# A transformer layer on one core: filler matmuls, a memset, two bias passes and the feed-forward weight load are moved

## The chip, the cores and the metric

The kernel runs on one core of one Trainium2 chip. The metric is the device time of one execution in microseconds, as the median of several runs. Engines are named as the profile names them: PE (TensorE matmul), PEld (its weight loads), DVE (VectorE), ACT (ScalarE), POOL (GpSimd) and SP (SyncE, which here only issues transfers).

## The reference, cut to what is computed

One layer over `x` of 2 x 1024 tokens and 256 features, in float32, with 16 heads of 16 features and a feed-forward width of 1024:

```python
xn = modulate(layernorm(x), *split(t_emb @ wt_attn + bt_attn))
q, k, v = heads(xn @ wq + bq), heads(xn @ wk + bk), heads(xn @ wv + bv)
attn = softmax(q @ k.T / sqrt(16))
x = x + (attn @ v) @ wo + bo
xn = modulate(layernorm(x), *split(t_emb @ wt_ffn + bt_ffn))
x = x + gelu(xn @ w1 + b1) @ w2 + b2
```

## The kernel before

The heads are worked through in 16 pairs; four pairs make a block (a batch and half of the features). A pair has 8 steps of 128 keys, so the middle of the kernel is one loop of steps `s` from -13 to 127, and every engine has its own hand-ordered program for that loop; semaphores tie them together. In a step PE makes score tiles twice: four "M" tiles (`score_max`, L820), whose row maxima DVE takes (L1111), 13 steps ahead of use, and four "E" tiles (`score_exp`, L831), whose exponentials ACT takes (L941), two steps ahead. Then PE weighs the values (`weigh_values`, L847). Some steps also carry side work: projections, the output projection "O" (L779), transposes "N" (L787).

**The head of the kernel** (first 36 us) normalises x and makes the first projections. PE begins with filler matmuls on a tile of zeros (`zero_sums`, L686), transposes a few vectors (L692), makes the modulation (L701: 16 matmuls of 2 columns), waits for seven small vectors that SP loads (`other_rows_in`, L708, issued at L459), transposes those (L709), transposes the normalised x (L724), runs two more fillers and starts the projections (L736). DVE fills one half of a row of ones in `stack` (`ones_row`, L1099), POOL the other half (L554); POOL and SP wait for both.

**The row maxima as data.** For the exponentials of pair p the maxima must stand as an extra row of `stack`. PE transposes them, ACT copies them (L932) and SP sends them by two small transfers (`store_max(p)`, L478, 4 KB each). PE waits for both before it makes the first E tile of the pair, at the top of step 8p - 2 (L873); nothing of that step or a later one can pass this wait.

**SP's order** in iteration p of its loop (L523): `store_max(p + 1)`, `spread_scales(p - 1)` (L512, L519), in iteration 9 the load of the feed-forward weights `w1` and `w2` (L530, two transfers of 1 MB), `move_output(p)` (L500, L504), and `load_head(p + 4)` (L415, six transfers), which waits for the pair's parts. All of these stand in one queue, SP's. POOL waits for the weights (L657), splits them into two parts each (L637, L639), and between the two splits inverts the sums of pair 9 (`invert`, L615).

**The bias on the attention output** is added by ACT in two halves per block (`add_bias`, L987), at the steps of the table `BIASED`.

Of the kernel before, what the change touches and what calls it, by code (L numbers as in the profile page):

```python
# [7 lines left out]
ACT = mybir.ActivationFunctionType  # L8
# [3 lines left out]
P = 128  # L12
# [10 lines left out]
def layer_program(nc, x, cond, ln1_w, ln1_b, ln2_w, ln2_b, wq, bq, wk, bk, wv, bv, wo, bo,  # L23
# [31 lines left out]
    with ExitStack() as ctx:  # L55
# [154 lines left out]
        spread(91, 1, pieces(*[("N", tg, c) for tg in (0, 1) for c in range(DC)]))  # L210
        MOMENTS = (77, 78, 79, 80, 81, 82, 83, 84)

        BIASED = {46: (0, 0), 47: (0, 1), 72: (1, 0), 73: (1, 1), 108: (2, 0), 109: (2, 1)}
        early_hidden = [("H", 0, f) for f in range(3)]
        for f in range(3):
            spread(STEPS - LEAD + 1 + 2 * f, 1, pieces(early_hidden[f]))
# [237 lines left out]
        @block.sync  # L454
        def _(sp):

            def load_rows(rows, at, vec, landed):
                r = vec.rearrange("(r k) -> r k", k=P)
                sp.dma_start(rows[at:at + r.shape[0], :], r).then_inc(landed, 16)  # L459

            for at, vec in ((LN_W[0], ln1_w), (LN_B[0], ln1_b), (BT[0], bt_attn)):
                load_rows(first_rows, at, vec, first_rows_in)
            load_x(sp, 1)
            for dst, src in ((wq_sb, wq), (wk_sb, wk)):
                sp.dma_start(dst[:, :, :], src.rearrange("(c k) n -> k c n", k=P)).then_inc(wqk_in, 16)
            for at, vec in ((LN_W[1], ln2_w), (LN_B[1], ln2_b), (BT[1], bt_ffn), (BQ, bq), (BK, bk),
                            (B1, b1), (BV, bv)):
                load_rows(other_rows, at - NFIRST, vec, other_rows_in)
            sp.dma_start(wv_sb[:, :, :], wv.rearrange("(c k) n -> k c n", k=P)).then_inc(wv_in, 16)
            load_x(sp, 2)  # L470
            load_x(sp, 3)
            sp.dma_start(wt_sb[:, 1, :, :], wt_ffn.rearrange("(c k) n -> k c n", k=P)).then_inc(wt_in[1], 16)

            def store_max(p):
                sp.wait_ge(*finished(("turn", p, 0)))
                for h in range(2):
                    row = ROWS * h + KS
                    sp.dma_start(stack[row:row + 1, 2 * (p % SLOTS), :].bitcast(F32),  # L478
                                 neg_max_t[TB * h:TB * h + TB, p % 2, :].bitcast(F32)).then_inc(max_row_in[p % 2], 16)

            sp.wait_ge(ones_made, 2)

            sp.wait_ge(full_split, 2)
            for h in range(2):
                load_head(sp, 0, h, HALVES[0])

            sp.wait_ge(full_split, 4)
            load_head(sp, 0, 0, HALVES[1])
            sp.wait_ge(*loaded(0))
            for p in range(1, SLOTS):  # L490
                for h in range(2):
                    load_head(sp, p, h)
            for dst, src in ((bo_all, bo), (b2_all, b2)):
                sp.dma_start(dst[:, :], src.partition_broadcast(P)).then_inc(bo_in, 16)
            sp.dma_start(wo_sb[:, :, :], wo.rearrange("(c k) n -> k c n", k=P)).then_inc(wo_in, 16)
            def move_output(p):

                b, c, head = pair_of(p)
                sp.wait_ge(out_t_ready, p + 1)
                sp.dma_start(sums_sb[:, p % 2, :], out_t[HD::32, :]).then_inc(sums_moved, 16)  # L500
                for j in range(4):
                    half, h = divmod(j, 2)
                    p0 = HD * (head + h)
                    sp.dma_start(attn_of[b][p0:p0 + HD, c, half * 512:(half + 1) * 512],  # L504
                                 out_t[32 * j:32 * j + HD, :]).then_inc(values_moved, 16)

            def spread_scales(p):

                _, _, head = pair_of(p)
                block = p // PER_BLOCK  # L510
                sp.wait_ge(rsum_ready, p + 1)
                sp.dma_start(sums_dram[p].rearrange("a h (n e) -> (a h n) e", e=16), rsum[:, p % 2, :]).then_inc(rsum_stored, 16)  # L512
                sp.wait_ge(rsum_stored, 16 * (p + 1))
                if block >= 2:

                    sp.wait_ge(attn_scaled, 2 * (block - 1))
                for h in range(2):
                    p0 = HD * (head + h)
                    sp.dma_start(scales[p0:p0 + HD, block % 2, :].rearrange("p (a t) -> p a t", a=2),  # L519
                                 sums_dram[p, :, h, :].partition_broadcast(HD)).then_inc(scales_in, 16)  # L520

            store_max(0)
            for p in range(PAIRS - 1):  # L523
                store_max(p + 1)
                if p:
                    spread_scales(p - 1)
                if p + SLOTS == 13:

                    for dst, src in ((w1_sb, w1), (w2_sb, w2)):
                        sp.dma_start(dst[:, :, :], src.rearrange("(c k) n -> k c n", k=P)).then_inc(w12_in, 16)  # L530
                move_output(p)
                if p + SLOTS < PAIRS:

                    sp.wait_ge(pv_step, TB * (p + 1))
                    sp.wait_ge(full_split, full_index[block_items((p + SLOTS) // PER_BLOCK)[-1]] + 1)
                    for h in range(2):
                        load_head(sp, p + SLOTS, h)
            spread_scales(PAIRS - 2)
            move_output(PAIRS - 1)
            spread_scales(PAIRS - 1)  # L540
            for t in range(0, NT, 2):
                sp.wait_ge(*finished(("Y", t // 4, t % 4 + 1)))
                sp.dma_start(out_tiles[:, t:t + 2, :], x_sb[:, t:t + 2, :]).then_inc(out_stored, 16)
            sp.wait_ge(out_stored, 16 * NT // 2)

        @block.gpsimd
        def _(pool):
# [62 lines left out]
            def invert(p):  # L610

                pool.wait_ge(sums_moved, 16 * (p + 1))
                if p >= 2:
                    pool.wait_ge(rsum_stored, 16 * (p - 1))
                nc.gpsimd.tensor_tensor(rsum[:, p % 2, :], sums_sb[:, p % 2, :], minus_one[:, :], ALU.pow).then_inc(rsum_ready, 1)  # L615
# [40 lines left out]
            invert(8)  # L656
            pool.wait_ge(w12_in, 32)  # L657
            split_raw(w1_high[:, :, :], w1_low[:, :, :], w1_sb[:, :, :], w_high_made, w_split)
            invert(9)
            split_raw(w2_high[:, :, :], w2_low[:, :, :], w2_sb[:, :, :], w_high_made, w_split, 4)  # L660
            root2(0)
            pool.wait_ge(rstd2_ready, 1)
            for t in range(TB):
# [17 lines left out]
        def _(pe):  # L681

            def zero_sums(times, n=512):

                for _ in range(times):
# [5 lines left out]
            pe.wait_ge(first_rows_in, 16 * 4)  # L691
            nc.tensor.transpose(psum[:, 4, 0:NFIRST], first_rows,  # L692
                                ident[0:NFIRST, 0:NFIRST]).then_inc(cols_psum, 1)
            zero_sums(1)
            pe.wait_ge(cols_ready, 1)

            def modulation(which):
# [198 lines left out]
        def _(act):  # L896
# [57 lines left out]
            for item in closed_in(head_work, "scalar"):  # L954
                if item == ("T", 0, 1):
                    deviation(1)
                if item == ("Q", 0, 0):
                    act.wait_ge(cols_ready, 2)
                if item == ("V", 0, 0):
                    deviation(2)  # L960
                    act.wait_ge(v_ones_made, 1)
                if item == ("V", 1, 1):
                    deviation(3)
                if item == ("V", 1, 0):

                    act.wait_ge(ones_made, 2)
                    act.wait_ge(full_split, 4)
                    load_head(act, 0, 1, HALVES[1])
                if item == ("Q", 1, 0):

                    nc.scalar.activation(std[:, NT:NT + 1], eps_col[:, 0:1], ACT.Exp)
                read_bank(item)
# [7 lines left out]
                    act.wait_ge(values_moved, 64 * p)  # L980
                nc.scalar.copy(out_t[:, :], psum[:, bank["S", p], :]).then_inc(out_t_ready, 1)  # L981

            def add_bias(block, half):
                b, c = divmod(block, DC)
                act.wait_ge(attn_scaled, 2 * block + half + 1)
                tokens = slice(half * 512, (half + 1) * 512)
                nc.scalar.activation(attn_of[b][:, c, tokens], attn_of[b][:, c, tokens], ACT.Identity,  # L987
                                     bias=cols[:, BV + c:BV + c + 1]).then_inc(attn_ready, 1)

            for s in range(-LEAD, STEPS):  # L990
                step, done = s + AHEAD, 0
# [14 lines left out]
                for item in closed_in(side_work[s], "scalar"):  # L1006
                    read_bank(item)
                if s in BIASED:
                    add_bias(*BIASED[s])

            take_sums(PAIRS - 1)
            for f in range(FC):
                gelu(0, f)
            for half in range(2):
                add_bias(PAIRS // PER_BLOCK - 1, half)
            for f in range(FC):
                gelu(1, f)
            for tg in (2, 3):
# [7 lines left out]
        def _(dve):  # L1026
            nc.vector.memset(eps_col[:, :], EPS).then_inc(stats_step, 1)
            nc.vector.memset(out_t[:, :], 0.0).then_inc(zeros_made, 1)

            def moments(tg):  # L1030
                dve.wait_ge(x_in[tg], 16)
# [64 lines left out]
            for item in block_items(0)[:2]:  # L1096
                split(item)
            deviations(2)
            ones_row(nc.vector, 0)  # L1099
            for item in block_items(0)[2:]:  # L1100
                split(item)
            moments(3)
            variances(3)
            deviations(3)
            modulation(1)

# [115 lines left out]
```

## Time and profile before

| | |
|---|---|
| median of 3 runs | 498.9 us (498.33 to 499.72) |
| the profiled execution, its own time | 498.9 us |
| its span, first to last instruction | 497.1 us |
| busy PE / DVE / ACT / POOL | 487.5 / 394.9 / 339.7 / 164.1 us |
| mean granted TensorE clock | 0.993 of full speed |

The profile is of one execution. Its own time is 1.8 us longer than its span; times of day below are microseconds from the start of the span. A row of the timeline gives start, duration, engine, line, operation, output and inputs, shape and how many instructions were merged into the row; in brackets stands how long the engine had been idle before it and what released it. The ends of matmuls are modelled, so rows of PE may overlap a little.

### The profile page before, as it was taken

What the parts mean: (1) busy time and instruction counts of PE and PEld (TensorE: products, weight loads), DVE (VectorE), ACT (ScalarE), POOL (GpSimd) and SP (SyncE); (2) the same over time, 40 slices, a digit from 0 to 9 for tenths busy, and PEclk for the clock granted to TensorE, in tenths of its full rate; (3) what the DMA queues carried; (4) which work ended last, traced back from release to release, by engine and by line L of the source; (5) the groups of instructions that cost most, each with busy time, mean ns of one, the idle gap of its engine ahead of it and who ended that gap; (6) DMA issues with size and microseconds to landing.
All of it is one profiled execution on the core that took longest, in us unless ns stands there. A gap on an engine that the chain in (4) does not pass through costs nothing.

```text
span 497.1 us, 9020 instructions
## 1 busy us (share of the span) xinstructions
PE 487.5 (98%) x3388; PEld 252.6 (51%) x3388; DVE 394.9 (79%) x726; ACT 339.7 (68%) x636; POOL 164.1 (33%) x149
## 2 busy tenths in 40 slices
PE   7999999999999999999999999999999999999997
PEld 4665663333333333333333433443333389898987
DVE  4677899999999999999998999999980064917271
ACT  1446358989888889898896678989898860323040
POOL 3088450012022582120272399823020600182000
PEclk8899999999999999999999999999999999999999
DMA  8149500053252450532505822451000010101011
GB/s 264 54 73 131 95 1 2 8 82 45 44 77 38 62 75 20 82 42 47 79 21 78 225 32 33 57 75 22 16 13 15 20 24 0 44 1 43 9 35 44
DMA packets 20559, 26.43 MB, mean 53 GB/s; under 512 B 8226, under 2 KB 14916, under 8 KB 20036
## 3 DMA queue, kind: packets, MB, share of 16 engines
q1 hardware_dynamic: 19564, 24.61, 28.2%
q10 hardware_dynamic: 952, 1.25, 1.0%
q8 instruction: 27, 0.44, 0.4%
q14 instruction: 16, 0.13, 0.1%
HBM read 8.67 MB, written 2.23 MB: 22 GB/s over the span
## 4 chain that ended last, share of the span: by engine, by line
PE 93%; DVE 3%; ACT 2%; DMA 1%; issue 1%; ACTq 0%
PE psum L847 25%; PE psum L820 23%; PE psum L812 22%; PE psum L831 12%; PE psum L779 3%; PE psum L736 3%; DVE neg_half L1111 2%; PE psum L755 1%; DMA attn<-in_L_cond_wt_attn 1%; PE psum L701 1%; PE psum L686 1%; PE psum L724 1%; PE psum L787 1%; ACT probs L941 1%; PE psum L770 1%
## 5 line engine op out<-in xcount | busy, mean ns | idle before, releaser
L1111 DVE TENSOR_REDUCE neg_half<-psum 128x1 f32<-128x512 f32 x512 | 312.8, 680 | 12.8 <-PE psum L820 11.5
L941 ACT ACTIVATE probs<-psum 128x512 f32<-128x512 f32 x512 | 271.8, 601 | 42.5 <-PE psum L831 38.8
L831 PE MATMUL psum<-stack 49*128 49x512 f32 x512 | 180.3, 452 | 0.4 <-ACT out_t L981 0.3
L820 PE MATMUL psum<-stack 48*128 48x512 f32 x512 | 173.0, 441 | 0.7 <-ACT probs L941 0.4
L847 PE MATMUL psum<-probs,v_sb 128*17 128x256 f32 (+1 forms) x1432 | 144.9, 477 | 0.2 <-ACT probs L941 0.2
L820 PEld LDWEIGHTS psum<-stack 48*128 48x128 f32 x512 | 77.6, 184 | 118.5 <-ACT probs L941 56.9
L615 POOL TENSOR_TENSOR wk_sb<-wq_sb,minus_one 128x16 f32<-128x16 f32 x15 | 43.6, 2905 | 163.7 <-DMA wq_sb<-out_t 163.7
L831 PEld LDWEIGHTS psum<-stack 49*128 49x128 f32 x512 | 78.2, 184 | 22.5 <-ACT probs L941 18.7
L949 ACT ACTIVATE hid_full<-psum,cols 128x512 f32<-128x512 f32 x32 | 21.6, 690 | 55.2 <-PE psum L812 54.7
L812 PE MATMUL psum<-xn_of,w_high 128*128 128x512 f32 x160 | 51.4, 402 | 0.8 <-ACT xn_of L915 0.8
L847 PEld LDWEIGHTS psum<-probs,v_sb 128*17 128x17 f32 x1432 | 23.7, 95 | 54.9 <-ACT probs L941 27.7
L812 PE MATMUL psum<-w_high,stack 128*128 128x256 f32 x256 | 47.1, 284 | 0.0
L1166 DVE CAST stack<-hid_full 128x512 fp32r<-128x512 f32 x32 | 13.5, 422 | 37.1 <-ACT hid_full L949 37.1
L812 PEld LDWEIGHTS psum<-w_high,stack 128*128 128x128 f32 x256 | 40.3, 192 | 0.2
L812 PE MATMUL psum<-w_low,stack 128*128 128x256 f32 x128 | 36.2, 283 | 0.0
L812 PEld LDWEIGHTS psum<-xn_of,w_high 128*128 128x128 f32 x160 | 28.9, 188 | 10.2 <-issue 2.8
L812 PE MATMUL psum<-xn_of,w_low 128*128 128x512 f32 x80 | 31.6, 395 | 0.0
L1132 DVE TENSOR_TENSOR x_sb<-psum,x_sb 128x256 f32<-128x256 f32 x16 | 5.9, 420 | 27.4 <-PE psum L812 27.4
L812 PEld LDWEIGHTS psum<-w_low,stack 128*128 128x128 f32 x128 | 24.6, 192 | 0.2
L1168 DVE TENSOR_TENSOR stack<-hid_full,stack 128x512 fp32r<-128x512 f32 x32 | 22.2, 693 | 1.1
L426 POOL TENSOR_SCALAR attn<-x_sb,mean_var,rstd 128x256 f32<-128x256 f32 x8 | 10.1, 1269 | 21.5 <-DVE stack L422 21.5
L812 PEld LDWEIGHTS psum<-xn_of,w_low 128*128 128x128 f32 x80 | 15.0, 187 | 3.7
(93 smaller groups left out, 344.9 us busy)
## 6 DMA issues: line engine op xcount, KB each, us to landing
stack<-parts SPq DMA_DIRECT2D x90, 128.0 KB, 4.4
attn<-out_t SPq DMA_DIRECT2D x64, 32.0 KB, 2.0
scales<-sums_dram SPq DMA_DIRECT2D x32, 64.0 KB, 2.1
w_sb<-in_L_cond_w SPq DMA_DIRECT2D x2, 1024.0 KB, 6.8
out_dram<-x_sb SPq DMA_DIRECT2D x8, 256.0 KB, 2.2
x_sb<-in_x SPq DMA_DIRECT2D x3, 512.0 KB, 7.3
stack<-parts SPq DMA_DIRECT2D x9, 64.0 KB, 2.5
x_sb<-in_x ACTq DMA_DIRECT2D x1, 512.0 KB, 3.4
```

The costliest lines, as they stand in the source:

```text
L615: nc.gpsimd.tensor_tensor(rsum[:, p % 2, :], sums_sb[:, p % 2, :], minus_one[:, :], ALU.pow).then_inc(rsum_ready, 1)
L736: mm = nc.tensor.matmul(to, (wq_sb if kind == "Q" else wk_sb)[:, piece, feats], xn_t[:, piece, tokens], start=(piece == 0), stop=(piece == ...
L779: last = nc.tensor.matmul(to[:, piece * D:(piece + 1) * D], attn_of[tg // 2][:, k, at:at + P], wo_sb[:, k, :], start=(k == 0), stop=(k == ...
L812: mm = nc.tensor.matmul(to, w[a], act[b], start=first and i == 0, stop=last and i == 2)
L820: nc.tensor.matmul(psum[:, bank["M", unit, side, h], :], stack_side(p, h, KS, 0)[:, qc * P:(qc + 1) * P], stack_side(p, h, KS, 1)[:, side ...
L831: nc.tensor.matmul(psum[:, bank["E", step, j], :], stack_side(p, h, KS + 1, 1)[:, kc * P:(kc + 1) * P], stack_side(p, h, KS + 1, 0)[:, hal ...
L847: last = nc.tensor.matmul(psum[32 * j:32 * j + VW, bank["S", p], queries], v_sb[:, b, kc, c * (H // DC) + head + j % 2, :], probs[:, step ...
L941: nc.scalar.activation(probs[:, step % PROBS, j, :], psum[:, bank["E", step, j], :], ACT.Exp, scale=SCALE).then_inc(act_done, 1)
L949: nc.scalar.activation(hid_full[:, n % 4, :], psum[:, bank["H", tg, f], :], ACT.Gelu, bias=cols[:, B1 + f:B1 + f + 1]).then_inc(hid_full_r ...
L1111: nc.vector.tensor_reduce(neg_half[:, p % 2, side, TB * h + qc:TB * h + qc + 1], psum[:, bank["M", unit, side, h], :], axis=AX_X, op=ALU.m ...
L1166: nc.vector.tensor_copy(hid_high[:, f, :], hid_full[:, n % 4, :]).then_inc(hid_high_ready, 1)
L1168: nc.vector.tensor_tensor(hid_low[:, f, :], hid_full[:, n % 4, :], hid_high[:, f, :], ALU.subtract).then_inc(hid_ready, 1)
```

## The change

Seven edits. (1) Three filler matmuls instead of one stand between the first transpose and the modulation on PE. (2) DVE fills its half of the row of ones as its third instruction, not after `deviations(2)`. (3) DVE makes `moments(3)` and `variances(3)` before the last two splits of block 0, not after. (4) ACT makes `deviation(3)` two reads earlier. (5) ACT waits for both halves of a block and adds the bias to them in one go. (6) POOL splits `w2` right after `w1` and inverts pair 9 after both. (7) SP issues the two weight loads at the end of iteration 8, right behind `load_head(12)` and ahead of `store_max(10)`.

```diff
-        BIASED = {46: (0, 0), 47: (0, 1), 72: (1, 0), 73: (1, 1), 108: (2, 0), 109: (2, 1)}
+        BIASED = {47: 0, 73: 1, 109: 2}
@@ SP, in the loop over p
-                if p + SLOTS == 13:
-                    for dst, src in ((w1_sb, w1), (w2_sb, w2)):
-                        sp.dma_start(dst[:, :, :], src.rearrange("(c k) n -> k c n", k=P)).then_inc(w12_in, 16)
                 move_output(p)
                 if p + SLOTS < PAIRS:
...
                     for h in range(2):
                         load_head(sp, p + SLOTS, h)
+                if p + SLOTS == 12:
+                    for dst, src in ((w1_sb, w1), (w2_sb, w2)):
+                        sp.dma_start(dst[:, :, :], src.rearrange("(c k) n -> k c n", k=P)).then_inc(w12_in, 16)
@@ POOL
             split_raw(w1_high[:, :, :], w1_low[:, :, :], w1_sb[:, :, :], w_high_made, w_split)
+            split_raw(w2_high[:, :, :], w2_low[:, :, :], w2_sb[:, :, :], w_high_made, w_split, 4)
             invert(9)
-            split_raw(w2_high[:, :, :], w2_low[:, :, :], w2_sb[:, :, :], w_high_made, w_split, 4)
@@ PE
-            zero_sums(1)
+            zero_sums(3)
@@ ACT
-                if item == ("V", 1, 1):
+                if item == ("V", 0, 1):
                     deviation(3)
...
-            def add_bias(block, half):
+            def add_bias(block):
                 b, c = divmod(block, DC)
-                act.wait_ge(attn_scaled, 2 * block + half + 1)
-                tokens = slice(half * 512, (half + 1) * 512)
-                nc.scalar.activation(attn_of[b][:, c, tokens], attn_of[b][:, c, tokens], ACT.Identity,
-                                     bias=cols[:, BV + c:BV + c + 1]).then_inc(attn_ready, 1)
+                act.wait_ge(attn_scaled, 2 * (block + 1))
+                for half in range(2):
+                    tokens = slice(half * 512, (half + 1) * 512)
+                    nc.scalar.activation(attn_of[b][:, c, tokens], attn_of[b][:, c, tokens], ACT.Identity,
+                                         bias=cols[:, BV + c:BV + c + 1]).then_inc(attn_ready, 1)
@@ DVE
             nc.vector.memset(out_t[:, :], 0.0).then_inc(zeros_made, 1)
+            ones_row(nc.vector, 0)
...
             deviations(2)
-            ones_row(nc.vector, 0)
+            moments(3)
+            variances(3)
             for item in block_items(0)[2:]:
                 split(item)
-            moments(3)
-            variances(3)
             deviations(3)
```

On SP's queue, around the end of iteration 8 and the start of iteration 9 (`w_sb<-in_L_cond_w` are the two weight loads, `stack<-neg_max_t` the two rows of maxima of pair 10, the `stack<-parts` rows ahead of them the end of pair 12's load):

```order
@@ -111,9 +111,9 @@
 L415 DMA stack<-parts 16x2x1024 x2
 L415 DMA stack<-parts 16x2048
+L537 DMA w_sb<-in_L_cond_w 128x2x1024
+L537 DMA w_sb<-in_L_cond_w 128x8x256
 L478 DMA stack<-neg_max_t 1x8x128 x2
 L512 DMA sums_dram<-wk_sb 128x16
 L519 DMA scales<-sums_dram 16x2x512 x2
-L530 DMA w_sb<-in_L_cond_w 128x2x1024
-L530 DMA w_sb<-in_L_cond_w 128x8x256
 L500 DMA wq_sb<-out_t 128x1x16
 L504 DMA attn<-out_t 16x512 x4
```

The two loads moved past five transfers: the two rows of maxima, the sums of pair 8 and their two spreads.

On PE, in the head, between the fillers at the start (`psum<-out_t`) and the modulation (L701):

```order
@@ -2,5 +2,5 @@
 L686 MATMUL psum<-out_t 128x512 x2
 L692 MATMUL psum<-ident,full 128x12
-L686 MATMUL psum<-out_t 128x512
+L686 MATMUL psum<-out_t 128x512 x3
 L701 MATMUL psum<-cols,attn 128x2 x8
 L709 MATMUL psum<-ident,full 128x22
```

Two more fillers stand ahead of the modulation; what follows is in the order that it had.

## Rows read from the trace of the kernel before

**Rows 1.** The page: the chain that ended last, share of the span by engine.

```profile
PE 93%; DVE 3%; ACT 2%; DMA 1%; issue 1%; ACTq 0%
```

**Rows 2.** Timeline of PE in the head: start, duration, engine, line, operation, tiles, count.

```profile
8.69 3.54 PE L701 MATMUL psum<-cols,attn 128*128 128x2 f32 x16 [2.25 <-DMA attn<-in_L_cond_wt_attn]
12.16 0.29 PE L709 MATMUL psum<-ident,full 22*128 22x22 f32 x1
12.39 1.97 PE L724 MATMUL psum<-ident,attn 128*128 128x128 f32 x8
14.15 2.47 PE L686 MATMUL psum<-out_t 128*128 128x512 f32 x4
16.45 1.02 PE L736 MATMUL psum<-xn_t,wq_sb 128*128 128x512 f32 x2
...
31.10 1.84 PE L701 MATMUL psum<-cols,attn 128*128 128x2 f32 x16
```

**Rows 3.** Stretches of the head: length, PE busy (count), granted clock, DMA share, GB/s.

```profile
6.50:8.50 2.00, 0.00 (x0) 1.00 0.97 335
8.50:15.30 6.80, 6.61 (x27) 0.50 0.90 307
15.30:18.00 2.70, 2.70 (x7) 1.00 0.00 2
```

**Rows 4.** Timeline of SP's queue around pair 10's row maxima.

```profile
261.37 5.23 SPq L415 DMA_DIRECT2D stack<-parts  x6
266.65 2.21 SPq L478 DMA_DIRECT2D stack<-neg_max_t  x2
...
272.37 0.94 SPq L530 DMA_DIRECT2D w_sb<-in_L_cond_w  x2
```

**Rows 5.** Timeline of PE: its first matmul in step 78.

```profile
271.16 0.50 PE L820 MATMUL psum<-stack 48*128 48x512 f32 x1
```

**Rows 6.** Waits, 268 to 272: waiter and releaser, total us, times, longest.

```profile
PEld psum L820 <- DMA stack<-neg_max_t: 0.3, 1, 0.3
```

**Rows 7.** Head: issues of the last small vector and of wv, and wv's us to landing.

```profile
5.31 0.33 SPq L459 DMA_DIRECT2D full<-in_L_cond_bv  x1
5.69 0.39 SPq L469 DMA_DIRECT2D wv_sb<-in_L_cond_wv  x1
...
wv_sb<-in_L_cond_wv SPq DMA_DIRECT2D x1, 256.0 KB, 6.3
```

**Rows 8.** Timeline of POOL and DVE: the two memsets, and DVE's first work in the head.

```profile
2.02 3.51 POOL L422 MEMSET stack<- 32x4096 f32 x1
...
5.42 0.17 DVE L1075 COPY cols<-psum 128x12 f32<-128x12 f32 x1 [4.01 <-PE psum L692]
...
7.90 1.38 DVE L426 TENSOR_SCALAR attn<-x_sb,mean_var,rstd 128x256 f32<-128x256 f32 x4
...
23.41 3.47 DVE L422 MEMSET stack<- 32x4096 f32 x1 [0.91 <-issue]
```

**Rows 9.** Timeline of POOL: first use of the weights, inversion of pair 9, normalising for N.

```profile
281.03 0.61 POOL L637 CAST w_high<-w_sb 128x512 fp32r<-128x512 f32 x1 [16.88 <-DMA w_sb<-in_L_cond_w]
...
288.68 2.91 POOL L615 TENSOR_TENSOR wk_sb<-wq_sb,minus_one 128x16 f32<-128x16 f32 x1
...
301.34 9.70 POOL L440 TENSOR_SCALAR xn_t<-x_sb,mean_var,rstd 128x256 f32<-128x256 f32 x8
```

**Rows 10.** DMA busy tenths, 266 to 282 in 40 slices of 0.4 us.

```profile
DMA  0695996112000002253929999999999999841159
```

**Rows 11.** Page: small output transfers, KB each, us to landing; timeline of the first N.

```profile
attn<-out_t SPq DMA_DIRECT2D x64, 32.0 KB, 2.0
...
311.02 0.60 PE L787 MATMUL psum<-ident,xn_t 128*128 128x128 f32 x4
```

**Rows 12.** Timeline of ACT (first half of block 0's bias) and of DVE there.

```profile
191.54 0.71 ACT L987 ACTIVATE attn<-attn,cols 128x512 f32<-128x512 f32 x1
...
182.37 13.24 DVE L1111 TENSOR_REDUCE neg_half<-psum 128x1 f32<-128x512 f32 x22
```

More of the change, by code:

```diff
@@ L1008, in _ @@
                 if s in BIASED:
-                    add_bias(*BIASED[s])
+                    add_bias(BIASED[s])
             take_sums(PAIRS - 1)
@@ L1013, in _ @@
                 gelu(0, f)
-            for half in range(2):
-                add_bias(PAIRS // PER_BLOCK - 1, half)
+            add_bias(PAIRS // PER_BLOCK - 1)
             for f in range(FC):
```

## The prediction

> **What bounds the kernel now.** I read the page first. The chain that ended last lies on PE for 93% of the span [rows 1]. So a microsecond that is taken from PE's program or put into it, almost anywhere, is one of the whole time, and an edit on another engine counts only where PE waits for it. Of the seven edits two touch such places: the fillers in the head, and the weight load ahead of the row maxima.
>
> In the head I followed PE's timeline. After its filler it stands idle for 2.25 us, until the modulation's weights arrive at 8.69, and from there to the projections at 16.45 it works without a gap [rows 2]. The granted clock was 1.00 while PE stood idle, fell to 0.50 (1.2 of 2.4 GHz) at about 8.5, and stayed there until 15.3 [rows 3]. At the low level the 16 matmuls of the modulation took 3.54 us; the same 16 took 1.84 us later, at the high level [rows 2]. That is the loss which more fillers could remove.
>
> In the middle I looked for the place where the moved load now stands. SP issues pair 12's load from 261.37, the two rows of maxima of pair 10 from 266.65 to 268.86, and the weights only at 272.37 [rows 4]. PE starts step 78 at 271.16 [rows 5]; the list of waits says that its weight load there waited 0.3 us for exactly those rows of maxima [rows 6]. So the rows arrive at 271.1 with nothing to spare: whatever delays them delays PE at once.
>
> **The change part by part. The fillers.** Two more fillers are four matmul instructions. At the high level a pair of 512 columns takes 1.02 us [rows 2], so four take at most 2.0 us, less where they overlap: PE is busy until 8.2 to 8.5 and not 6.45, and the clock should still be high at 8.69. The modulation then ends at about 8.69 + 1.84 = 10.5, not 12.2 [rows 2]. But the next instruction, L709, waits for the seven small vectors. The last of them is issued at 5.31, the next transfer of that queue, wv, at 5.69, and wv took 6.3 us to land [rows 7]: the vectors land between 5.31 + 6.3 = 11.6 and 5.69 + 6.3 = 12.0, an estimate. I take 11.85. So L709 starts at 11.85 and not at 12.16: 0.3 us are won, and 1.3 us of the 1.7 become a new wait. What comes behind it depends on the clock. If it falls again over this wait and the light work before it, the transposes and fillers take what they took (1.97 and 2.47 us) and the gain is 0.3 us. If it holds, they take about half for the transposes (1.0 us less) and about 0.7 us less for the fillers, of which a part already ran fast: Q starts near 14.7 to 14.8, and the gain is 1.8 us. PE had fallen after an idle stretch of 2.2 us; with 1.3 us idle and a modulation that did not lift the clock when it ran at the low level [rows 3], I take the first: -0.3, with -1.8 as the end.
>
> **The memset, the moments and the deviation.** DVE's memset takes 3.47 us [rows 8]. At its new place it falls into the 4.01 us in which DVE waits for PE's first transpose (1.41 to 5.42) [rows 8]: it ends at 4.9. At its old place it delayed two splits that only feed transfers, while PE went on with projections; PE gains nothing there. Cover gone, it costs: POOL fills its half from 2.02 for 3.51 us [rows 8], and no row shows the two at once. If DVE had to wait for POOL it would end at 5.5 + 3.5 = 9.0; its statistics and normalising, which now run from 5.42 to 9.28 [rows 8], would end at 12.9, and the transposes would start about 0.6 us late. I take 0, with +0.6 as the end. The Trainium skill bears on this bound (SBUF — State Buffer, section "Who interferes with whom"): a VectorE instruction with at most one SBUF input and outside its two-port modes does not contend with GpSimd. By it the term is 0; no row here shows the overlap. The earlier moments and deviation go into time in which DVE waits for ACT, so 0.
>
> **The weight load.** It moves from 272.37 to 266.65, 5.7 us earlier, and past five transfers. POOL had the weights at 281.03 [rows 9]; shifted alone that is 275.3. But pair 12's load still fills the transfer engines until about 268.8 (the first seven slices), and the weights kept them full for about 6 us, from 274 to 280 [rows 10]; started at 269 they end at 275, and POOL's wait ended 1.1 us after the traffic did, so 276.1. The maxima stand behind them in the same queue: they land with the weights or just after, 275.3 to 276.6, and I take 276.1. PE, which started at 271.16 [rows 5], stands still for 4.9 us (4.1 to 5.5). Behind PE's wait are all tiles of step 78 and later, and so DVE's maxima and ACT's exponentials: nobody works ahead. That queueing is what the rows show: the maxima are 4 KB each, were issued from 266.65, but reached PE at 271.1, 4.5 us later, with pair 12's load ahead of them, while small output transfers land in 2.0 us [rows 4, 5, 11].
>
> A stall of that length has a second price. PE's clock fell after 2.2 us without work and stayed low for 6.8 us [rows 3]. After 4.9 us it should be low as well. Steps 75 to 82 carry output projections and are bound by PE, so each microsecond of work at the low level loses half. Between no low stretch (0) and one like the head's (6.8 / 2 = 3.4 us) I take the middle, +1.7.
>
> **POOL's order and the bias.** With the weights at 276.1 POOL splits both by 291.4 (one takes 7.65 us, from 281.03 to 288.68 [rows 9]) and inverts pair 9 in 2.9 us, by 294.3, while SP, late with everything by the stall, asks for it after 296: 0. POOL's normalising (from 301.34) starts earlier, but its first four tiles, half of 9.70 us, were done by 306.2 and PE took them at 311.02 [rows 9, 11]: no gain either. A bias half is 0.71 us on ACT; DVE's 22 maxima ran on past it and past the second half, a step later, without a gap (13.24 us, 0.60 each) [rows 12]. Together they hold up exponentials by one half more, then by none: 0, with 0.4 as the end for all three blocks.
>
> **The sum**, against the profiled execution's own 498.9 us, which is also the median: 498.9 - 0.3 + 4.9 + 1.7 = 505.2 us. With all ends on the cheap side: 498.9 - 1.8 + 4.1 + 0 = 501.2; on the dear side: 498.9 - 0.3 + 5.5 + 3.4 + 0.6 + 0.4 = 508.5.
>
> **The rivals.** (a) The stall comes, but the clock does not cost (it rises soon, or other work hides it): 498.9 - 0.3 + 4.9 = 503.5. For it: the mean clock of the whole run is near full speed. Against: the head's long low stretch [rows 3]. (b) The stall and its clock come, but the head keeps its clock: 498.9 - 1.8 + 4.9 + 1.7 = 503.7. (c) The other side: the maxima are not held up. They are 8 KB against 2 MB, and if they pass the weights in the queue, or are served between them, they land at about 271.1 plus the 0.94 us that SP spends on issuing the weights, at most 1 us late, and with the clock held in the head the time is 498.9 - 1.8 + 0.5 = 497.6, or below; with every bit of the head's gain and no delay 497.1. It decides at a stall of 1.8 us: below that the change is faster. Against it stand the 4.5 us that the maxima needed behind pair 12's load. The Trainium skill has a rule that leans this way (DMA: Bandwidth & Descriptors, section "Two DMAs through the same engine are not ordered"): descriptors of one queue start in order but are pipelined, and a later one may be through before an earlier one has finished writing. (d) The head's gain is eaten and the transfers are not delayed: no change, 498.6. It has the same evidence against it as (c).
>
> **How the numbers follow.** Forecast (stall and low clock, head nearly unchanged) 0.52; (a) 0.18; (b) 0.15; (c) 0.08; (d) 0.07. The predicted time is the forecast's 505.2. The range, from 501.2 to 508.0, takes in the forecast's bounds, (a) and (b), and leaves out (c), (d) and the outermost mishaps. A measurement of this kernel can tell about 0.3% (1.5 us) from no change. Forecast, (a) and (b) are slower by more than that: 0.85. (d) and the weaker half of (c) are within it: 0.10. Faster: 0.05.
>
> **What would show it.** In the changed kernel's trace: a wait of PE's for the transfer of the maxima of about 5 us at step 78, the weights landing near 276 and the maxima right behind; a granted clock of 0.50 for some microseconds after it; in the head PE busy until after 8, the modulation in under 2 us, and a wait of PE's ahead of L709. The forecast is wrong if the maxima land before 273, if no low clock follows the wait, or if the projections start near 14.7.

## The result, and the profile after

The changed kernel takes 506.85 us in the median (505.45 to 507.75, 4 runs), the kernel before in the same session 499.28 us (498.33 to 499.72): a ratio of 1.0151, 95% interval 1.0119 to 1.0183. That is 7.6 us slower; 505.2 was predicted, with 501.2 to 508.0 as the range.

The profiled execution took 504.66 us, the shortest of five, so it holds some 2 us less of the loss than the median. Its mean clock was 0.992 and that of the other four 0.990; where their clock was low, no profile shows. The page of it: span, PE's busy time, the granted clock in 40 slices, and the chain that ended last.

```profile
span 502.9 us, 9028 instructions
...
PE 489.4 (97%) x3392; PEld 251.8 (50%) x3392; DVE 391.9 (78%) x726; ACT 339.7 (68%) x636; POOL 164.8 (33%) x149
...
PEclk9999999999999999999998899999999999999999
...
PE 90%; DMA 3%; ACT 2%; DVE 2%; SPq 1%; issue 1%; ACTq 0%
```

PE's share of the chain fell from 93% [rows 1] to 90%, and transfers rose from 1% to 3%. The clock has a dent in slices 22 and 23, and none at the head.

**The place of the loss.** SP's queue around pair 10's row maxima, which answers to [rows 4]:

```profile
264.17 2.25 SPq L537 DMA_DIRECT2D w_sb<-in_L_cond_w  x2
266.47 1.42 SPq L478 DMA_DIRECT2D stack<-neg_max_t  x2
```

PE's timeline from the end of step 77 on, which answers to [rows 5]:

```profile
267.45 1.13 PE L779 MATMUL psum<-wo_sb,attn 128*128 128x256 f32 x4
274.52 0.79 PE L820 MATMUL psum<-stack 48*128 48x512 f32 x1 [5.95 <-DMA stack<-neg_max_t]
...
275.67 1.91 PE L847 MATMUL psum<-probs,v_sb 128*17 128x512 f32 x8
...
278.66 1.75 PE L779 MATMUL psum<-wo_sb,attn 128*128 128x256 f32 x4
...
281.01 1.05 PE L847 MATMUL psum<-probs,v_sb 128*17 128x512 f32 x8
```

The waits from 262 to 280 (total, times, longest), and the busy tenths of the transfer engines from 262 to 282 in slices of 0.5 us, and POOL's first use of the weights:

```profile
ACT probs L941 <- PE psum L831: 11.2, 6, 7.0
DVE neg_half L1111 <- PE psum L820: 9.1, 5, 6.4
...
PE psum L820 <- DMA stack<-neg_max_t: 5.9, 1, 5.9
```

```profile
DMA  9980899961889999999999300006400000000000
```

```profile
274.18 0.61 POOL L637 CAST w_high<-w_sb 128x512 fp32r<-128x512 f32 x1 [12.50 <-DMA w_sb<-in_L_cond_w]
```

A wait of 0.3 us of PE's weight load [rows 6] became one of 6.3, or of 5.95 at its matmul, and DVE and ACT, which take their work from PE's tiles, stood still behind it (6.4 and 7.0 us in one piece). The weights kept the transfer engines full from 267 to 273, and the maxima came 1.5 us after that: PE had them at 274.52, POOL the weights at 274.18. Behind the wait the same eight matmuls of L847 took 1.91 us and, from 281.01 on, 1.05 us.

**The clock.** Stretches of the changed kernel: length, busy time and count of PE, PEld, DVE, ACT and POOL, then the granted clock, DMA share and GB/s.

```profile
8.79:13.56 4.77, 4.66 (x30) 3.60 (x30) 3.95 (x20) 1.63 (x3) 0.00 (x0) 1.00 1.08 366
...
273.10:279.90 6.80, 5.38 (x19) 2.22 (x20) 2.58 (x4) 2.17 (x4) 5.49 (x7) 0.50 0.10 25
280.00:282.00 2.00, 2.00 (x16) 0.45 (x15) 1.55 (x4) 1.03 (x2) 1.92 (x3) 1.00 0.00 0
```

In the head the clock stayed at 1.00 where it had been 0.50 for 6.8 us [rows 3]; at the new wait it fell to 0.50 for 6.8 us. PE's timeline in the head, which answers to [rows 2]:

```profile
5.39 3.57 PE L686 MATMUL psum<-out_t 128*128 128x512 f32 x6
8.79 1.84 PE L701 MATMUL psum<-cols,attn 128*128 128x2 f32 x16
10.74 0.24 PE L709 MATMUL psum<-ident,full 22*128 22x22 f32 x1
...
13.56 1.02 PE L736 MATMUL psum<-xn_t,wq_sb 128*128 128x512 f32 x2
```

PE was busy until 8.96, the modulation took 1.84 us and not 3.54, and the transpose of the small vectors (L709) followed it without a wait. The projections (L736) start at 13.56 and not at 16.45 [rows 2]: 2.9 us won in this execution.

### The profile page after: what moved, and what is told of

Same layout as the page of the kernel before. It is cut to its first block, busy times and chain, and to the rows that moved or that the text cites. A ratio compares the mean times of both kernels' runs of the same rounds, so it can differ in the third digit from the quotient of the medians.

```text
span 502.9 us, 9028 instructions
## 1 busy us (share of the span) xinstructions
PE 489.4 (97%) x3392; PEld 251.8 (50%) x3392; DVE 391.9 (78%) x726; ACT 339.7 (68%) x636; POOL 164.8 (33%) x149
## 4 chain that ended last, share of the span: by engine, by line
PE 90%; DMA 3%; ACT 2%; DVE 2%; SPq 1%; issue 1%; ACTq 0%
PE psum L847 24%; PE psum L820 22%; PE psum L812 22%; PE psum L831 11%; PE psum L736 3%; PE psum L779 3%; DMA stack<-neg_max_t 2%; DVE neg_half L1111 2%; PE psum L755 1%; ACT probs L941 1%; DMA full<-in_L_cond_bv 1%; PE psum L686 1%; PE psum L787 1%; PE psum L724 1%; PE psum L770 1%
## 5 line engine op out<-in xcount | busy, mean ns | idle before, releaser
L847 PE MATMUL psum<-probs,v_sb 128*17 128x256 f32 (+1 forms) x1432 | 145.8, 479 | 0.2 <-ACT probs L941 0.2
L847 PEld LDWEIGHTS psum<-probs,v_sb 128*17 128x17 f32 x1432 | 23.7, 95 | 55.4 <-ACT probs L941 29.3
L779 PE MATMUL psum<-wo_sb,attn 128*128 128x256 f32 x64 | 16.6, 402 | 0.0
```

What stands on the lines that cost most here:

```text
L779: last = nc.tensor.matmul(to[:, piece * D:(piece + 1) * D], attn_of[tg // 2][:, k, at:at + P], wo_sb[:, k, :], start=(k == 0), stop=(k == ...
L847: last = nc.tensor.matmul(psum[32 * j:32 * j + VW, bank["S", p], queries], v_sb[:, b, kc, c * (H // DC) + head + j % 2, :], probs[:, step ...
```

## The experiments

Ratios are to runs of the kernel before in the same session and on the same chip (its medians were 499.6 to 499.7 us). 95% intervals are in brackets. In the code, `...` marks what is left out, and the comments are added here.

### Which edit costs

**The load put back into iteration 9, the other six edits kept.**

```diff
+                if p + SLOTS == 13:
+                    for dst, src in ((w1_sb, w1), (w2_sb, w2)):   # ahead of move_output(p)
...
-                if p + SLOTS == 12:
-                    for dst, src in ((w1_sb, w1), (w2_sb, w2)):   # behind load_head
...
```

> The changed kernel with the weight load put back to iteration 9, behind the spreads of pair 8; the other six edits stay. Theory (the load ahead of the row maxima costs all that was lost): in the changed trace PE waits 5.95 us at step 78 instead of about 0.3, and step 78 takes 5.82 us instead of 3.38, together about 8.2 us. Without it 506.85 - 8.2 = about 498.6 in the median, and down to 496.5 where the head runs as in that trace (projections at 13.56 instead of 16.45). Rival (the joined bias halves, the memset or POOL's order cost as well): above 500.5.

Measured: 497.19 us, ratio 0.9949 [0.9932, 0.9967]. The changed kernel without its early load is faster than the kernel before, by 2.5 us. The load alone makes 1.0151 - 0.9949 = 0.0202, about 10 us, where 8.2 had been expected from the changed kernel's profile.

**Only the load moved, nothing else.** The same two hunks, the other way round, in the kernel before.

> The kernel before with nothing but the weight load moved ahead of pair 10's row maxima. Theory: about 8.2 us slower than before, 507.5, with a wait of PE's of about 6 us for the maxima at step 78 and a granted clock of 0.50 for some microseconds behind it. Rival (the stall needs another edit, for instance POOL's order or the shifted head): less than 4 us slower, below 503.5.

Measured: 509.23 us, ratio 1.0190 [1.0167, 1.0214], 9.5 us. Both ways round the load costs 9.5 to 10 us; 6.6 had been worked out. PE's timeline, and a stretch of it:

```profile
277.73 0.79 PE L820 MATMUL psum<-stack 48*128 48x512 f32 x1 [7.12 <-DMA stack<-neg_max_t]
```

```profile
273.90:287.50 13.60, 9.77 (x36) 3.47 (x36) 4.86 (x9) 3.76 (x7) 7.37 (x8) 0.50 0.12 42
```

In this execution both parts were larger than in the changed kernel's: a wait of 7.12 us and the low clock for 13.6.

**Only the two fillers added.**

```diff
-            zero_sums(1)
+            zero_sums(3)
             pe.wait_ge(cols_ready, 1)
```

> The kernel before with nothing but three fillers instead of one ahead of the modulation. Theory (the fillers hold the clock through the modulation): the projections start near 13.6 instead of 16.45, 2.9 us faster, 496.4. Rival (the forecast's: the clock falls again behind the modulation, or the small vectors are waited for): 0.3 us faster, 499.0. If both happen in different executions, the times lie between, and spread.

Measured: 498.19 us, ratio 0.9965 [0.9948, 0.9982], a gain of 1.7 us (0.9 to 2.6). In the profiled execution the modulation ran at the high clock (1.92 us), but the clock fell behind it, and L736 started at 16.25, hardly earlier than before. The executions are not alike: four of twelve ran with a mean clock of 0.999 or 1.000 and took 495.7 to 497.1 us, the others, at 0.996 or 0.997, 497.8 to 499.1. The profiled one is of the slower kind, as a stretch of its head shows:

```profile
12.80:16.20 3.40, 3.40 (x6) 1.39 (x5) 2.51 (x9) 1.50 (x3) 0.00 (x0) 0.50 0.27 99
```

Its clock was low for 3.4 us and not for 6.8 [rows 3]; in the changed kernel's profiled execution, above, it did not fall in the head at all.

**The fillers and the load undone: memset, moments, deviation, joined bias and POOL's order alone.**

> The changed kernel without its fillers and without its early load: what is left are the memset, the moments, the deviation, the joined bias and POOL's order. The prediction put each of these at 0, with ends of +0.6 for the memset and +0.4 for the bias. So the ratio to the kernel before should be 1.000, between 0.998 and 1.002. Rival: the changed kernel with the load undone gained 0.5% and the fillers alone 0.35%, so one of these five gains about 0.15%, 0.8 us (ratio 0.9985).

Measured: 499.50 us, ratio 0.9994 [0.9978, 1.0010]. Together they are worth 0.3 us, with 0.5 us of loss and 1.1 us of gain as the interval's ends: what was put at zero is zero as far as can be told.

### What holds the maxima up

**The loads issued by ACT, on its own queue.**

```diff
...
+                if s == 75:   # ACT, in its loop over the steps
+                    act.wait_ge(full_split, full_index[block_items(3)[-1]] + 1)
+                    for dst, src in ((w1_sb, w1), (w2_sb, w2)):
+                        act.dma_start(dst[:, :, :], src.rearrange("(c k) n -> k c n", k=P)).then_inc(w12_in, 16)
```

> The changed kernel, but ACT issues the two weight loads (at its step 75, near 263 to 265 us) on its own queue, so that the maxima of pair 10 have only pair 12's load ahead of them in SP's queue; the same 2 MB share the same transfer engines at the same time. Theory (order in SP's queue holds the maxima up): PE's wait at step 78 falls from 5.95 us to under 1.5, no low clock follows, and the time is 497 to 499. Rival (the full transfer engines hold them up, whatever the queue): the wait stays at 4 to 6 us and the time near 506.

Measured: 504.37 us, ratio 1.0113 [1.0078, 1.0149], an interval that overlaps the changed kernel's. The wait shrank to 3.75 us and did not go; this is read from the shortest execution of six (501.44 us), so in the others it may have been longer. ACT also issued earlier than I had meant, at 260.9, ahead of the time at which pair 12's load had run, as the queues of SP and ACT, PE's and POOL's timelines and the busy tenths of the transfer engines (from 262, slices of 0.5 us) show:

```profile
264.18 1.41 SPq L478 DMA_DIRECT2D stack<-neg_max_t  x2
```

```profile
260.90 0.38 ACTq L1010 DMA_DIRECT2D w_sb<-in_L_cond_w  x1
...
261.32 1.46 ACTq L1010 DMA_DIRECT2D w_sb<-in_L_cond_w  x1
```

```profile
272.21 0.50 PE L816 MATMUL psum<-stack 48*128 48x512 f32 x1 [3.75 <-DMA stack<-neg_max_t]
```

```profile
274.94 0.61 POOL L633 CAST w_high<-w_sb 128x512 fp32r<-128x512 f32 x1 [13.73 <-DMA w_sb<-in_L_cond_w]
```

```profile
DMA  9913799999999999999999354400000000000011
```

Alone in their queue with pair 12's load, the maxima still took 8.0 us from issue to use (264.18 to 272.21), and the engines were full from 264.5 to 273. They did reach PE before POOL had the weights (274.94), although the weights had been issued first. So the next run moved the issue a step later.

**The same at step 76.**

```diff
-                if s == 75:
+                if s == 76:
```

> As the run with the loads on ACT's queue, but a step later: there ACT issued them at 260.9 to 262.8 us, before pair 12's load had run, so that both filled the engines ahead of the maxima. At step 76 ACT issues them near 264.3 to 266, at about the time when SP issues the maxima, still on another queue than theirs. Theory A (the order of one queue is the price): PE's wait at step 78 under 1.5 us, time 497 to 499. Theory B (the transfer engines are full with bytes issued earlier, whichever queue they came by): a wait of 2.5 to 5 us, shorter than the 5.95 of the changed kernel because the two queues share the engines, and 501 to 505. The run with the loads issued earlier on that queue showed 3.75 us.

Measured: 504.22 us, ratio 1.0090 [1.0061, 1.0119]. The profiled execution was the longest of the six, with a clock that stayed low for 17 us; only its wait is read here.

```profile
266.74 2.36 SPq L478 DMA_DIRECT2D stack<-neg_max_t  x2
```

```profile
266.68 0.39 ACTq L1010 DMA_DIRECT2D w_sb<-in_L_cond_w  x1
```

```profile
274.12 0.79 PE L816 MATMUL psum<-stack 48*128 48x512 f32 x1 [2.73 <-DMA stack<-neg_max_t]
```

```profile
277.38 0.61 POOL L633 CAST w_high<-w_sb 128x512 fp32r<-128x512 f32 x1 [13.09 <-DMA w_sb<-in_L_cond_w]
```

The first weight load was issued in the same moment as the maxima (the queues of SP and ACT, and the timelines of PE and POOL, above). The maxima reached PE 5.0 us after SP had issued the last of them (269.10 to 274.12), against 2.2 us in the kernel before (268.86 to 271.1 [rows 4, 5]). The wait of 2.7 us lies in the range of theory B, the full engines, and above that of theory A. The order of the queue counts as well: here too the maxima passed the weights, which POOL had 3.3 us after them (277.38). That the full engines are what holds them up there is argued and not shown by an edit of its own, since pair 12's load still stands ahead of them in their queue.

**Half of the weights early: w1 ahead of the maxima, w2 in the old place.**

```diff
+                if p + SLOTS == 13:
+                    for dst, src in ((w2_sb, w2),):   # ahead of move_output(p)
...
-                    for dst, src in ((w1_sb, w1), (w2_sb, w2)):   # behind load_head(12)
+                    for dst, src in ((w1_sb, w1),):
```

> The changed kernel, but only w1 (1 MB) is issued at the end of iteration 8; w2 stands in iteration 9 where both stood before. Theory (the maxima wait for all bytes ahead of them in the queue): 1 MB is 3 us of full engines, so PE waits about 3 us at step 78 (2.4 to 3.5), and with the low clock behind it the time is 501 to 503.5. Rival (one transfer ahead or two does not matter, the maxima wait for a fixed hand-over): the wait stays at 5 us or more and the time near 506. Rival of no price for the clock: 500.

Measured: 504.82 us, ratio 1.0118 [1.0096, 1.0141]. Half the bytes early cost 0.0169 of the 0.0202 that all of them cost (against the run with the load undone), and its interval overlaps the changed kernel's; the wait was 4.45 us, not 2.4 to 3.5. SP's queue, PE's timeline, and what the transfer engines moved (slices of 0.5 us from 262):

```profile
266.49 0.91 SPq L541 DMA_DIRECT2D w_sb<-in_L_cond_w  x1
267.45 2.07 SPq L478 DMA_DIRECT2D stack<-neg_max_t  x2
```

```profile
275.35 0.62 PE L824 MATMUL psum<-stack 48*128 48x512 f32 x1 [4.45 <-DMA stack<-neg_max_t]
```

```profile
GB/s 0 139 98 115 74 82 229 49 74 303 98 115 213 25 164 319 393 401 393 298 48 57 28 25 25 3 0 0 12 143 109 43 186 242 365 389 387 358 121 4
```

At 272 the rate is down from 393 to about 50, and from 273 to 274.5 it stands at 25 to 28: about a sixteenth of 393, which is what one of sixteen engines would move. Most of the megabyte was through at 272, as I had worked out; a remainder that ran at that rate ended near 274.5, and the maxima came behind it. I read this as one engine that lagged, which is not shown; its cause is open, and no run was spent on it. The profile with the load alone, where the wait was 7.12 us, has such an end too: 28, 23 and 17 GB/s from 275.5 to 277.

**The weights right behind the maxima, ahead of the sums and spreads of pair 8.**

```diff
                 store_max(p + 1)
+                if p + SLOTS == 13:
+                    for dst, src in ((w1_sb, w1), (w2_sb, w2)):
...
```

> The changed kernel, but the weights are issued in iteration 9 right behind the two rows of maxima of pair 10 and ahead of the sums of pair 8 and their spreads. Theory (what stands ahead in the queue counts, not what stands behind): PE waits at most 0.5 us at step 78, the weights land some 4 us earlier than in the kernel before, and the time is that of the changed kernel with the load undone, ratio 0.993 to 0.997. Rival (the traffic itself holds the maxima up, even from behind): a wait of 2 to 5 us and a time above that of the kernel before; the spreads of pair 8's sums, now behind 2 MB, are the other thing that could come late: POOL and DVE would then show waits for them of 5 us or more.

Measured: 497.89 us, ratio 0.9970 [0.9954, 0.9986]; its interval overlaps that of the run with the load undone. SP's queue, the wait from 262 to 292, and POOL's first use of the weights:

```profile
264.70 2.16 SPq L478 DMA_DIRECT2D stack<-neg_max_t  x2
266.90 0.95 SPq L528 DMA_DIRECT2D w_sb<-in_L_cond_w  x2
...
275.54 0.80 SPq L519 DMA_DIRECT2D scales<-sums_dram  x2
```

```profile
PEld psum L820 <- DMA stack<-neg_max_t: 0.3, 1, 0.3
```

```profile
275.40 0.61 POOL L637 CAST w_high<-w_sb 128x512 fp32r<-128x512 f32 x1 [13.23 <-DMA w_sb<-in_L_cond_w]
```

The same 2 MB, issued right behind the maxima instead of right ahead of them, cost PE nothing: a wait of 0.3 us as before [rows 6]. POOL had the weights at 275.40, 5.6 us earlier than in the kernel before [rows 9], and the time is no shorter for it. The spreads were issued 10.8 us behind the maxima (275.54 for 264.70), where they had stood within 5.7 us of them [rows 4]; no engine shows a wait for them between 262 and 300.

### What the clock costs

**PE kept busy ahead of the wait, with repeats of one projection of step 77.**

```diff
-                    for k in range(DC):
+                    for k in list(range(DC)) * (6 if (tg, pr, piece) == (0, 1, 0) else 1):
```

> The changed kernel, in which PE repeats the first half tile of one output projection of step 77 five times more (the last pass gives the result, so nothing is left out), right ahead of the wait for pair 10's maxima: about 5.3 us more work in a wait of 5.95 us. Theory (the wait's second price is the clock that falls in it): PE waits for less than 1 us, the clock stays at 1.00, step 78 takes 3.4 us instead of 5.8, and the time is 2.4 us shorter, 504.4. Rival (step 78 is slow because DVE and ACT start empty, or because of the transfers): no change, 506.9, or slower by the work that was added.

Measured: 505.44 us, ratio 1.0116 [1.0095, 1.0138]. PE's timeline and a stretch behind the wait:

```profile
266.80 5.45 PE L779 MATMUL psum<-wo_sb,attn 128*128 128x256 f32 x24
273.87 0.50 PE L820 MATMUL psum<-stack 48*128 48x512 f32 x1 [1.62 <-DMA stack<-neg_max_t]
```

```profile
275.50:282.30 6.80, 6.80 (x28) 2.83 (x24) 3.76 (x8) 2.75 (x6) 6.48 (x8) 0.50 0.03 9
```

The repeats were too few: 1.62 us of wait were left, and the clock fell behind them for as long as behind 5.95. The expectation that it would stay up missed, so the next run used more repeats.

**The same with eight passes.**

```diff
+                    for k in list(range(DC)) * (8 if (tg, pr, piece) == (0, 1, 0) else 1):
```

> The changed kernel, but PE repeats one projection of step 77 seven extra times (some 7.5 us of matmuls) in front of its wait for the maxima; the same with five extra times left a wait of 1.6 us and the clock still fell. Theory: with no wait left, or under 0.5 us, the granted clock stays at 1.00 through steps 78 to 80, and 503 to 505 is measured though nothing arrives earlier: the low clock behind the wait cost some 2 us or more. Rival: the clock falls all the same, and the time is 505.5 to 507 like the changed kernel's.

Measured: 503.88 us, ratio 1.0094 [1.0070, 1.0119]. The maxima came as late as ever, but the clock stayed up:

```profile
268.23 7.17 PE L779 MATMUL psum<-wo_sb,attn 128*128 128x256 f32 x32
276.32 0.50 PE L820 MATMUL psum<-stack 48*128 48x512 f32 x1 [0.91 <-DMA stack<-neg_max_t]
...
279.69 0.50 PE L820 MATMUL psum<-stack 48*128 48x512 f32 x1
```

```profile
274.00:282.00 8.00, 7.09 (x43) 3.04 (x41) 4.78 (x10) 3.77 (x8) 5.83 (x7) 1.00 0.09 23
```

The clearest reading of the clock's price is the length of step 78, from its first matmul to that of step 79: 3.37 us here (276.32 to 279.69), 5.82 in the changed kernel (274.52 to 280.34). DVE and ACT start behind late maxima in both, and what differs behind the wait is the clock: 2.4 us. With six passes, where the clock fell later, steps 78 and 79 took 4.80 and 4.99 us, against 3.37 and 3.49 here: 2.9 us.

The times say the same less firmly. Against the changed kernel the ratios give 1.0151 - 1.0094 = 0.0057, 2.8 us (with both intervals some 0.8 to 4.8). Against the run with six passes, whose clock fell, they give only 0.0022, 1.1 us, and those two intervals overlap. What is left against the run with the load undone, 1.0094 - 0.9949 = 0.0145 or 7.2 us, I take for the stall itself. This profile agrees: 7.17 - 1.13 us of repeats and 0.91 of wait, 6.95 together.

### Can the head keep its clock

**The load undone, and one more filler between the modulation and the wait for the small vectors.**

```diff
             modulation(0)
+            zero_sums(1)
             pe.wait_ge(other_rows_in, 16 * 7)
```

> The changed kernel with the load back in iteration 9, and one more filler (two matmuls, 0.9 us) between the modulation and PE's wait for the small vectors. That wait was 0.2 to 1.1 us in the profiles, and the clock fell behind it in most of them. Theory: with the filler the clock holds until the first projection, which starts at 13.6 to 14.6 us, and the ratio to the kernel before is 0.990 to 0.994. Rival: the filler only delays the transposes where the vectors have landed, or the clock falls in spite of it: ratio 0.994 to 0.998, no better than with the load undone alone.

Measured: 497.71 us, ratio 0.9968 [0.9956, 0.9981]. PE's timeline in the head:

```profile
10.79 1.10 PE L686 MATMUL psum<-out_t 128*128 128x512 f32 x2
11.83 0.23 PE L710 MATMUL psum<-ident,full 22*128 22x22 f32 x1
...
14.64 1.02 PE L737 MATMUL psum<-xn_t,wq_sb 128*128 128x512 f32 x2
```

The mechanism held and the gain did not come. Eight of twelve executions ran at a mean clock of 1.00, but the filler itself stands in the way for 1.1 us: L737 starts at 14.64 in an execution that kept its clock, against 13.56 in the changed kernel's. No version beats the changed kernel with its load put back.

## Why the prediction came out as it did

**What bounds the kernel: right.** Only the two edits that touch what PE waits for changed the time; the other five together are worth 0.3 us.

**The load stalls PE at step 78: right in place and kind, too small.** 4.9 us (4.1 to 5.5) were forecast; 5.95 was seen in the changed kernel's profile, 7.12 with the load alone, 7.2 by the ratios. That the maxima "land with the weights or just after" held: PE had them 0.34 us after POOL had the weights (274.52 and 274.18), and 0.38 to 0.39 us after in the other three profiles in which both loads stood ahead of them in SP's queue. The mis-sized term is the time until they land. From the issue of the weights to PE's start the forecast has 9.45 us (266.65 to 276.1), the changed kernel's profile 10.35 (264.17 to 274.52), the other three 10.5 to 11.7. In the first of these the difference can be followed. SP issued the weights 2.5 us earlier than forecast and PE was at the wait 2.6 us earlier, since the head had won more, but the traffic was over only 2.0 us earlier (273 for 275), and the maxima came 1.5 us after it and not 1.1. Where the rest of the spread comes from is open; in the profile with the load alone the traffic trailed off, as shown above.

**Why they are held up: right as far as it went.** The prediction spoke of one queue. The runs on ACT's queue show that this is only part: with the queue's order gone, 2.7 to 3.75 us of wait stayed, while the engines were full. Rival (c), that the maxima pass the weights, fell: in every profile where the 8 KB stood behind the 2 MB in one queue, PE waited for them until the weights were through. On a queue of their own they did pass them, by 2.7 and 3.3 us (272.21 for 274.94, 274.12 for 277.38), and PE still waited. The rule that it leaned on (the Trainium skill, DMA: Bandwidth & Descriptors, "Two DMAs through the same engine are not ordered") allows a later transfer to be through before an earlier one has finished writing; no run here shows it within one queue, the least wait with the weights ahead in the same queue, where PE had no repeats to do, being 5.95 us, or 4.45 with half of them.

**The clock behind the stall: right, and somewhat more.** 1.7 us (0 to 3.4) were forecast; by the ratios 2.8, and in the profile step 78 took 5.82 us (its first matmul at 274.52, that of step 79 at 280.34) where it had taken 3.38 in the kernel before, so 2.4; with PE kept busy and the clock held it took 3.37. Rival (a), no price for the clock, fell. Load and clock together had been put at 6.6 us and were 9.5 to 10.

**The head: the step that missed.** I took the low end, -0.3, because the modulation would wait until 11.85 for the small vectors and the clock would fall over that wait. By the prediction's own sign (projections near 14.7) this part was wrong. In the changed kernel's profile L709 started at 10.74 without a wait, the clock held, and 2.9 us were won, so that the head went as in rival (b), which had been given 0.15, and further than its 1.8; in the median the fillers alone won 1.7, the value of my other end (-1.8).

Two things decide the gain, and both differ from execution to execution. The landing of the vectors was estimated from that of the next transfer, wv; in the profiles with three fillers L709 (the same transpose, whatever its line there) started between 10.53 and 11.73. Where it started at 11.65 and 11.73, in the runs with half of the weights early and with the fillers alone, and the clock fell, the projections started at 16.15 and 16.25: the path that I had forecast. Where it started by 11.01 and the clock fell, they started at 14.91 to 15.31, and where the clock held, at 13.34 to 13.72. The wait's length alone does not tell which it will be: with six passes of the repeated projection the clock held over 0.40 us ahead of L709, with eight it fell behind 0.39. With the fillers alone that is most of the spread in the times: 495.7 to 497.1 us with the clock held, 497.8 to 499.1 with it lower.

**The small edits: zero, as forecast.** The memset cost nothing, though it ended at 5.79 and not at 4.9. Timeline of DVE and POOL in the changed kernel:

```profile
2.32 3.47 DVE L422 MEMSET stack<- 32x4096 f32 x1 [0.91 <-issue]
...
5.82 0.17 DVE L1076 COPY cols<-psum 128x12 f32<-128x12 f32 x1
...
2.02 3.51 POOL L422 MEMSET stack<- 32x4096 f32 x1
```

Both ran at once in the time that each took alone [rows 8]; the +0.6 for one behind the other did not come. By the rule that was weighed there (the Trainium skill, SBUF — State Buffer, "Who interferes with whom") they do not contend, and the trace now agrees, with 3.47 and 3.51 us. DVE's first copy came 0.4 us later and PE, with fillers ahead of it, did not wait.

**The sum.** The load's terms were some 3 us too small, and the head's gain was 1.4 us larger than forecast by the fillers alone, 2.2 by the run with the load undone (0.0051, 2.5 us). The two errors lie on opposite sides, so that the total missed by 1.65 us while its terms missed by more. That it came so near is partly luck.

## What to carry to other kernels

Before a large transfer is issued earlier, look for the small one that somebody waits for and that will now stand behind it: here the bytes in front of it counted, those in its own queue most, and by the runs on the other queue probably those on the transfer engines too. The same 2 MB cost about 10 us right ahead of 8 KB of row maxima and nothing that could be measured right behind them, and another queue took away only part of the wait. An early landing was worth nothing here in any case, since the engine that uses the weights was not on the chain.

## What the runs showed of the hardware that was not expected

- The clock fell to 0.50 behind a wait of 1.62 us as it had behind 5.95, and stayed up over one of 0.91, in one profile each. The low stretch behind waits at the same place was 6.8 us in the changed kernel and 13.6 with the load alone, so it is not the price of the wait's length alone.
- The last part of a transfer can trail: with 1 MB ahead of the maxima, the rate stood at about a sixteenth of its peak for 1.5 us, and PE waited for what came behind.
- Behind 2 MB in one queue, 8 KB reached PE 0.34 to 0.39 us after POOL had the 2 MB, in four profiles of four. With the 2 MB on another queue they came 2.7 and 3.3 us before it, and one of these still took 8.0 us from issue to use, with pair 12's load ahead of it and the engines full.
